# TensorE's order in a slot of the attention: scores, then the product with values, then a piece of the output product

## The chip, the cores and the metric

The kernel runs on one core of one Trainium2 chip. The metric is the time of one execution in device microseconds (us). A core has a matrix engine (TensorE, PE in the profile), a vector engine (DVE), a scalar engine (ACT), a general one (GpSimd, POOL in the profile), a queue engine (SyncE, SP) and 16 DMA engines that all queues share. Each engine works through its own list of instructions in order and meets the others only at semaphores.

## The reference

A cross-attention block and a gated low-rank feed-forward, on inputs of 2 batches, all in float32:

```python
def _L0_xattn_ref(latents, context, Wq, Wk, Wv, Wo, q_norm_w, k_norm_w):
    kv = jnp.concatenate([context, latents], axis=1)        # 1024 + 512 = 1536 keys
    q, k, v = latents @ Wq, kv @ Wk, kv @ Wv                 # 32 query heads, 8 key heads, 128 wide
    q, k = rms_norm(q, q_norm_w), rms_norm(k, k_norm_w)
    scores = jnp.einsum('bhgqd,bhkd->bhgqk', qg, k) * scale  # groups of 4 query heads
    probs = jax.nn.softmax(scores, axis=-1)
    out = jnp.einsum('bhgqk,bhkd->bhgqd', probs, v)
    return out @ Wo                                          # (2, 512, 4096) @ (4096, 1024)

x = x + _L0_xattn_ref(_layernorm(x), ctx, Wq, Wk, Wv, Wo, q_norm_w, k_norm_w)
x = x + _L0_ffn_ref(_layernorm(x), A, B, Wr)                 # top 16 of 64 experts, rank 16
```

## The kernel before, in words

Three stages follow one another in time: the projections (`projections`, to about 980 us), the attention with the output product (`attention`, about 980 to 2490 us) and the feed-forward (`experts`, to the end). Every product of two float32 matrices is made of three matmuls in the type fp32r: each operand is split into a high and a low part, and high x high, high x low and low x high are added up in PSUM (`split_matmul`, lines 49 to 53).

**Slots.** The attention is written as one long list of slots; each engine has its own loop over the same slots (`run(k)`), k counts the 8 key heads and a ninth pass that only drains. One pass has 96 slots: 2 batches x 4 query heads x 12 tiles. What an engine does in slot s belongs to tile s minus a lag, so that the stages of different tiles overlap. TensorE's loop (lines 985 to 1037) does up to three things in a slot:
- *Scores.* One of the three 512-column chunks of keys for 128 queries, three matmuls into the bank group `ps_s` (lines 987 to 1000, lag 12). Two groups of three banks alternate. Before a chunk is written, the rows of two turns before must have been read for the last time by DVE (`s_lo`, line 997).
- *A piece of the output product* (`wo_part`, lines 1002 to 1021). A unit is 12 matmuls into the bank `ps_m`, cut into parts of 3, 3, 2, 2 and 2 that go to five successive slots; the sixth has none. A unit's first part waits until DVE has added the unit before to the result (`s_add`), and the first unit of a batch also for `o_lo` of the last head. The first pieces come in slot 82 of the first pass.
- *The product with values* (lines 1023 to 1035, lag 31). For one tile of 128 keys, three matmuls into the bank `ps_o`, accumulated over the 12 tiles of a head. It waits for POOL's copy of the tile (`s_clo`, line 1031) and, at the first tile of a head, until ACT has copied `ps_o` out (`s_oraw`). It ends with `s_pv`.

**What the other engines do.** DVE takes maxima of the scores (line 1150), makes their negative (1179), the reciprocal of the sum (1160) and the low half of the probabilities in f16 (1142), in two pieces, the second of which comes only behind the maxima of the next rows; it also adds finished units of the output product (1174). ACT makes the exponentials (1094), the high half (1104), and at a head's end copies `ps_o` to `oraw` (1089) and makes `o_hi` (1113). SP sends both halves through DMA transposes into `pt16` (line 908). POOL turns a transposed tile into fp32r, high half (950) and low half (952); line 947 lets it begin only when the product with values of two tiles before is done, since `pt_hi` and `pt_lo` have two buffers, and at a head's first tile it waits for the transposes (lines 943 to 946). Further POOL makes `o_lo` once a head (958) and splits the pieces of Wo (968, 971). ACT's queue also fetches queries, keys, values and the raw pieces of Wo.

In the last rows of a half (the fourth head's last 128 queries) the chunks of the scores are taken in the order 1, 2, 0 (`chunks`, line 819), elsewhere 0, 1, 2. In the ninth pass there are no scores after slot 11; some units of the output product are packed into three slots with 4 matmuls each (`END_SLOTS`), and the layer norm of the feed-forward begins on DVE and ACT beside the last products with values.

Of the kernel before, what the change touches and what calls it, by code (L numbers as in the profile page):

```python
# [26 lines left out]
NB = 2  # L27
# [8 lines left out]
GRP = HEADS // KVH  # L36
QT = SQ // P
KT = SK // P
# [10 lines left out]
def split_matmul(nc, out, w_hi, w_lo, x_hi, x_lo, start, stop):  # L49

    nc.tensor.matmul(out, w_hi, x_hi, start=start, stop=False)  # L51
    nc.tensor.matmul(out, w_hi, x_lo, start=False, stop=False)  # L52
    return nc.tensor.matmul(out, w_lo, x_hi, start=False, stop=stop)  # L53
# [652 lines left out]
def attention(nc, stores, loads, wo, x, wr_t, acc, ident, p16, stage, hgw, norm, s_wr):  # L706
# [6 lines left out]
    HB = NB * GRP  # L713
# [11 lines left out]
    LAG_V = LAG_S + 19  # L725
# [10 lines left out]
    V_CHUNK = loads.VT  # L736

    with ExitStack() as ctx:
# [3 lines left out]
        def sem(name):  # L742
            return ctx.enter_context(nc.semaphore(name))

        k_hi, k_lo, q_hi, q_lo, v_hi, v_lo = loads.k_hi, loads.k_lo, loads.q_hi, loads.q_lo, loads.v_hi, loads.v_lo
        pt_hi, pt_lo, o_lo = loads.pt_hi, loads.pt_lo, loads.o_lo
# [12 lines left out]
        ps_o = ctx.enter_context(nc.psum_tensor("ps_o", [P, SQ], F32))  # L759
# [17 lines left out]
        s_chi = sem("b_chi")  # L777
        s_clo = sem("b_clo")
        s_pv = sem("b_pv")
        s_oraw = sem("b_oraw")  # L780
# [10 lines left out]
        def exists(k, y):  # L791

            return not (isinstance(k, int) and (k == 0 and y < 0 or k == KVH and y >= 0))

        def tiles(k, y):

            return k * BODY + (BODY + y + 1)

        def tops(k, t, each=1):

            return k * (each * TOPS) + each * (TOPS + t + 1)
# [5 lines left out]
        def heads(k, n):  # L807

            return k * HB + (HB + n + 1)
# [5 lines left out]
        def splits(k, i):  # L815

            return k * (2 * GRP) + (2 * GRP + i + 1)

        def chunks(n, i):


            return (1, 2, 0) if n % GRP == GRP - 1 and i == QT - 1 else (0, 1, 2)
# [22 lines left out]
        def wo_part(k, s):  # L845


            places = END_SLOTS if isinstance(k, int) and k == KVH else WO_SLOTS
            if s not in places:
                return None  # L850
            back, b, u, z0, z1 = places[s]
            if isinstance(k, int) and k == 0 and back:
                return None
            return (b * N_WO + u) - back * NB * N_WO, b, u, z0, z1
# [7 lines left out]
        def last_units(k):  # L862
            return isinstance(k, int) and k == KVH
# [8 lines left out]
        def shared(k, y):  # L872

            return last_units(k) and y >= -KT

        def slots(k):
            return range(LAST + 1 if last_units(k) else BODY)
# [12 lines left out]
        def stores_done(eng):  # L890
            for sem, count in stores:
                eng.wait_ge(sem, count)

        @block.sync
        def _(sp):
            sp.sem_inc(s_wst, 32 * GRP)
            for r in range(2):
                sp.sem_inc(s_thi[r], 8 * TOPS)
                sp.sem_inc(s_tlo[r], 8 * TOPS)

            def turn(k, t, half, ready, done):

                n, i = t // QT, t % QT
                sp.wait_ge((s_chi, s_clo)[half], tiles(k, (n - 2) * KT + KT - 1))
                sp.sem_inc(s_carry, 1)
                sp.wait_ge(ready, tops(k, t, 2))
                sp.sem_inc(s_carry, 1)
                sp.dma_start(pt16[:, n % 2, half * KT:(half + 1) * KT, i * P:(i + 1) * P],
                             p16[:, t % 2, half, :], transpose=True).then_inc(done[t % 2], 16)

            def run(k):
                for s in slots(k):
                    t = at(k, s, LAG_THI, NCH)
                    if t is not None:
                        turn(k, t, 0, s_hi, s_thi)
                    t = at(k, s, LAG_TLO, NCH)
                    if t is not None:
                        turn(k, t, 1, s_lo, s_tlo)

            stores_done(sp)  # L920
            sp.dma_start(acc[:, :, :], x.rearrange("(t p) d -> p t d", p=P)).then_inc(s_acc, 16)
            run(0)
            for k in range(1, KVH + 1):
                run(k)
            sp.wait_ge(s_clo, tiles(KVH, -1))
            sp.dma_start(hgw[:, 0, :].rearrange("p (j n) -> p j n", j=DC),
                         wr_t.rearrange("(j p) n -> p j n", p=P)).then_inc(s_wr, 16)
# [50 lines left out]
        @block.tensor  # L978
        def _(pe):
            pe.sem_inc(s_score, BODY)  # L980
            pe.sem_inc(s_pv, BODY)
            pe.sem_inc(s_wo, NB * N_WO)
            stores_done(pe)

            def run(k):
                for s in slots(k):
                    y = s - LAG_S
                    if exists(k, y):
                        n, e = y // KT, y % KT
                        i, t = e // NCH, y // NCH  # L990
                        c = chunks(n, i)[e % NCH]
                        b, r = n % HB // GRP, n % 2
                        if e == 0:
                            pe.wait_ge(loads.s_q[r], k * (16 * HB) + 32 * (n // 2 + 1))
                        if i == 0 and n % GRP == 0:
                            pe.wait_ge(loads.s_k[c], k * (32 * NB) + 32 * (n // GRP + 1))
                        pe.wait_ge(s_lo, tops(k, t - 2, 2) - (1 if c == 0 else 0))
                        ks, qs = k_hi[:, loads.key_place(b, c), :], slice(i * P, (i + 1) * P)
                        split_matmul(nc, ps_s[:, t % 2, c, :], q_hi[:, r, qs], q_lo[:, r, qs],
                                     ks, k_lo[:, loads.key_place(b, c), :], True, True).then_inc(s_score, 1)  # L1000

                    if wo_part(k, s):
                        v, b, u, z0, z1 = wo_part(k, s)
                        if z0 == 0:
                            if u == 0:
                                pe.wait_ge(s_olo, heads(k, v // N_WO * GRP + GRP - 1))
                            if b == 0 and u % GRP == 0:
                                back = 0 if v >= 0 else 1
                                pe.wait_ge(s_wlo, splits(k, u + GRP - 1 - back * 2 * GRP))
                            if alternate(k, b) and u == 1:  # L1010
                                pe.wait_ge(s_oraw, heads(k, -1))
                            else:
                                pe.wait_ge(s_add, units(k, v - 1 - (1 if alternate(k, b) and u > 1 else 0)))
                        qs, ws = slice(u % GRP * P, (u % GRP + 1) * P), slice(u // GRP * CW, (u // GRP + 1) * CW)
                        for z in range(z0, z1):
                            h = z // 3
                            o_half, w_half = ((o_hi(b, h), wo_hi), (o_lo[:, b, h, :], wo_hi), (o_hi(b, h), wo_lo))[z % 3]
                            last = nc.tensor.matmul(wo_bank(k, b, u), o_half[:, qs], w_half[:, h, ws],  # L1018
                                                    start=z == 0, stop=z == NP - 1)
                        if z1 == NP:  # L1020
                            last.then_inc(s_wo, 1)

                    y = s - LAG_V
                    if exists(k, y):
                        n, j = y // KT, y % KT
                        b = n % HB // GRP
                        if n % GRP == 0 and j % V_CHUNK == 0:
                            pe.wait_ge(loads.s_v[j // V_CHUNK], k * (32 * NB) + 32 * (n // GRP + 1))
                        if j == 0:
                            pe.wait_ge(s_oraw, heads(k, n - 1))  # L1030
                        pe.wait_ge(s_clo, tiles(k, y))
                        if shared(k, y):
                            pe.wait_ge(s_chi, tiles(k, y))
                        split_matmul(nc, ps_o[:, :], v_hi[:, j, :], v_lo[:, j, :],
                                     pt_hi[:, y % 2, :], pt_lo[:, y % 2, :], j == 0, j == KT - 1).then_inc(s_pv, 1)
                    if last_units(k) and s in SPREAD_AT:
                        norm.spread_tensor(pe, SPREAD_AT[s], yn, ps_s[:, 0, 0:2, :])

            run(0)
            for k in range(1, KVH + 1):  # L1040
                run(k)
# [489 lines left out]
```

## Time and profile before

| | |
|---|---|
| median of 3 runs | 2696.05 us (2688.57 to 2704.45) |
| the profiled execution: its own time, its span | 2702.25 us, 2700.5 us |
| PE busy (matmuls) | 2592.3 us, 96% |
| PE's weight loads | 2097.8 us, 78% |
| DVE, ACT, POOL busy | 1616.7 (60%), 1215.9 (45%), 1512.6 us (56%) |
| mean granted clock of TensorE | 0.987 |
| DMA: moved, share in the attention | 472.35 MB; 9 tenths or more in nearly every slice |

The profile is of one execution. A busy share is the time in which an engine has an instruction in hand; the end of a matmul is modelled, and matmuls overlap, so the distance of two starts tells more than the duration of one (a matmul shows 0.39 us, while one starts every 0.23 us). In the rows `x2` means two instructions merged into one row; the number in brackets at the end is the time for which the engine had been idle before the instruction, and what ended that. The times of rows are microseconds from the start of the span.

### The profile page before, as it was taken

The page shows a single profiled execution, that of the slowest core. Times are in us where ns is not written, and L with a number is a line of the kernel's source. Part 1 is how long each engine was busy: PE and PEld are TensorE (multiplying, and loading weights), DVE is VectorE, ACT ScalarE, POOL GpSimd, SP SyncE. Part 2 cuts the span into 40 slices and gives each one's busy share as a digit, 9 for nine tenths or more (in the row PEclk, how much of TensorE's full clock was granted, in tenths as well). Part 3 has the DMA queues.
Part 4 walks back from the last instruction along what each step waited for, and adds up shares of the span by engine and source line. Part 5 has one row for each costly group of instructions (what it writes and reads, how often), then busy time and mean ns, then how long its engine had stood idle before and what let it go on. Part 6 is the DMA issues. An engine that isn't in the chain of part 4 may idle for free. (4 is left out here: it accounts for less than half of the span.)

```text
span 2700.5 us, 36400 instructions
## 1 busy us (share of the span) xinstructions
PE 2592.3 (96%) x11392; PEld 2097.8 (78%) x11392; DVE 1616.7 (60%) x2785; ACT 1215.9 (45%) x1908; POOL 1512.6 (56%) x1860
## 2 busy tenths in 40 slices
PE   7999999899999978999999999999999999998999
PEld 5888888688888856788787787887877787876777
DVE  6421244553124457777777777777877777874642
ACT  3211122221112246666666666666666666662210
POOL 4210555531045507877768778778787787783411
PEclk9999999899999989999999999999999999999999
DMA  6443555554346669999999999999999999992411
GB/s 210 133 133 99 159 170 181 187 153 129 101 141 187 210 177 191 217 203 210 205 190 226 203 213 202 215 204 224 191 221 205 205 215 205 204 198 51 137 51 39
DMA packets 1084535, 472.35 MB, mean 175 GB/s; under 512 B 817088, under 2 KB 1005504, under 8 KB 1084352
## 3 DMA queue, kind: packets, MB, share of 16 engines
q1 hardware_dynamic: 859808, 285.55, 53.4%
q10 hardware_dynamic: 224544, 184.60, 22.4%
q8 instruction: 86, 1.41, 0.2%
q14 instruction: 97, 0.79, 0.1%
HBM read 180.62 MB, written 88.08 MB: 100 GB/s over the span
## 5 line engine op out<-in xcount | busy, mean ns | idle before, releaser
L950 POOL TENSOR_SCALAR arena_a<-pt 128x512 fp32r<-128x512 f16 x756 | 467.6, 619 | 398.2 <-PE ps_o L53 303.0
L1150 DVE TENSOR_REDUCE mx<-ps_s 128x1 f32<-128x512 f32 x768 | 527.2, 688 | 269.5 <-PE ps_s L53 266.8
L1094 ACT ACTIVATE ps_s<-ps_s,nm 128x1536 f32<-128x1536 f32 x256 | 387.9, 1515 | 357.2 <-DVE nm L1179 357.2
L1142 DVE SCALAR_TENSOR_TENSOR rows<-ps_s,ri,rows 128x512 f16<-128x512 f32 (+1 forms) x512 | 517.3, 1010 | 37.2 <-DMA pt<-rows 20.4
L952 POOL TENSOR_SCALAR arena_b<-pt 128x512 fp32r<-128x512 f16 x768 | 475.0, 618 | 8.1 <-PE ps_o L53 7.8
L1104 ACT ACTIVATE rows<-ps_s,ri 128x512 f16<-128x512 f32 (+1 forms) x512 | 432.8, 898 | 97.3 <-DVE ri L1160 97.3
L217 POOL TENSOR_SCALAR w_hi<-stage_a 128x2048 fp32r<-128x2048 f32 x46 | 90.2, 1960 | 563.2 <-PE ps_u L53 522.2
L51 PE MATMUL ps_s<-arena_a,arena_b 128*128 128x512 f32 x768 | 309.2, 403 | 39.4 <-DVE rows L1142 30.2
L51 PE MATMUL ps_o<-arena_a 128*128 128x512 f32 x768 | 305.8, 398 | 19.1 <-POOL arena_b L952 16.6
L51 PE MATMUL ps_u<-w_hi,kvx_hi 128*128 128x512 f32 x768 | 306.6, 399 | 2.8 <-DVE e_lo L513 2.8
L53 PE MATMUL ps_s<-arena_a,arena_b 128*128 128x512 f32 x768 | 305.7, 398 | 0.0
L52 PE MATMUL ps_o<-arena_b,arena_a 128*128 128x512 f32 x768 | 303.6, 395 | 0.0
L52 PE MATMUL ps_s<-arena_a,arena_b 128*128 128x512 f32 x768 | 303.4, 395 | 0.0
L53 PE MATMUL ps_o<-arena_a 128*128 128x512 f32 x768 | 301.8, 393 | 0.0
L53 PE MATMUL ps_u<-w_hi,kvx_lo 128*128 128x512 f32 x768 | 300.2, 391 | 0.0
L52 PE MATMUL ps_u<-w_lo,kvx_hi 128*128 128x512 f32 x768 | 299.3, 390 | 0.0
L474 DVE TENSOR_REDUCE ss<-sq 128x4 f32<-128x512 f32 x112 | 76.7, 685 | 347.5 <-ACT sq L366 347.5
L366 ACT ACTIVATE sq<-ps_u 128x512 f32<-128x512 f32 x112 | 67.0, 598 | 385.3 <-PE ps_u L53 385.3
L1018 PE MATMUL ps_m<-wo_hi,arena_b 128*128 128x512 f32 x624 | 225.6, 394 | 1.9 <-DVE acc L1174 1.7
L51 PE MATMUL ps_u<-w_hi,arena_a 128*128 128x512 f32 x512 | 205.4, 401 | 19.4 <-DVE arena_b L465 13.0
L51 PEld LDWEIGHTS ps_s<-arena_a,arena_b 128*128 128x128 f32 x768 | 146.1, 190 | 92.4 <-DVE rows L1142 43.8
L219 POOL TENSOR_TENSOR w_lo<-stage_a,w_hi 128x2048 fp32r<-128x2048 f32 x46 | 212.0, 4609 | 3.8
(147 smaller groups left out, 4425.7 us busy)
## 6 DMA issues: line engine op xcount, KB each, us to landing
stage_a<-in_w_kvq SPq DMA_DIRECT2D x48, 1024.0 KB, 5.7
q_hi_s<-e_hi ACTq DMA_DIRECT2D x64, 256.0 KB, 2.4
q_lo_s<-e_lo ACTq DMA_DIRECT2D x64, 256.0 KB, 2.8
w_raw<-in_wo ACTq DMA_DIRECT2D x64, 256.0 KB, 4.0
arena_b<-q_hi_s ACTq DMA_DIRECT2D x62, 256.0 KB, 3.5
arena_b<-q_lo_s ACTq DMA_DIRECT2D x62, 256.0 KB, 4.4
k_hi_s<-e_hi ACTq DMA_DIRECT2D x48, 256.0 KB, 2.4
k_lo_s<-e_lo ACTq DMA_DIRECT2D x48, 256.0 KB, 2.8
```

The source lines that it names most:

```text
L51: nc.tensor.matmul(out, w_hi, x_hi, start=start, stop=False)
L52: nc.tensor.matmul(out, w_hi, x_lo, start=False, stop=False)
L53: return nc.tensor.matmul(out, w_lo, x_hi, start=False, stop=stop)
L217: nc.gpsimd.tensor_scalar(hi, raw, 1.0, 1.0, ALU.mult, ALU.mult).then_inc(s_hi, 1)
L219: nc.gpsimd.tensor_tensor(lo, raw, hi.bitcast(F32), ALU.subtract).then_inc(s_lo, 1)
L950: nc.gpsimd.tensor_scalar(pt_hi[:, y % 2, :], pt16[:, n % 2, j, :], 1.0, 1.0, ALU.mult, ALU.mult).then_inc(s_chi, 1)
L952: nc.gpsimd.tensor_scalar(pt_lo[:, y % 2, :], pt16[:, n % 2, KT + j, :], 1.0, 1.0, ALU.mult, ALU.mult).then_inc(s_clo, 1)
L1018: last = nc.tensor.matmul(wo_bank(k, b, u), o_half[:, qs], w_half[:, h, ws], start=z == 0, stop=z == NP - 1)
L1094: nc.scalar.activation(whole, whole, ACT.Exp, bias=nm[:, t % 2:t % 2 + 1], accum_out=rs[:, t % 2, 0:1]).then_inc(s_exp, 1)
L1104: nc.scalar.activation(p16[:, t % 2, 0, part.start * CW:part.stop * CW], ps_s[:, t % 2, part, :].rearrange("p c q -> p (c q)"), ACT.Copy, ...
L1142: nc.vector.scalar_tensor_tensor(p16[:, t % 2, 1, part.start * CW:part.stop * CW], ps_s[:, t % 2, part, :].rearrange("p c q -> p (c q)"), ...
L1150: nc.vector.reduce_max(mx[:, t % 2, i:i + 1], ps_s[:, t % 2, chunks(t // QT, t % QT)[i], :], AX.X)\
```

## The change

In TensorE's loop the block of the product with values moves ahead of the block of the output product. The text of both blocks, their waits and their signals stay as they are. The order in a slot was: scores, piece of the output product, product with values; it becomes: scores, product with values, piece of the output product.

```diff
--- before.py
+++ after.py
@@ -999,6 +999,19 @@
                         split_matmul(nc, ps_s[:, t % 2, c, :], q_hi[:, r, qs], q_lo[:, r, qs],
                                      ks, k_lo[:, loads.key_place(b, c), :], True, True).then_inc(s_score, 1)
 
+                    y = s - LAG_V
+                    if exists(k, y):
+                        n, j = y // KT, y % KT
+                        b = n % HB // GRP
+                        if n % GRP == 0 and j % V_CHUNK == 0:
+                            pe.wait_ge(loads.s_v[j // V_CHUNK], k * (32 * NB) + 32 * (n // GRP + 1))
+                        if j == 0:
+                            pe.wait_ge(s_oraw, heads(k, n - 1))
+                        pe.wait_ge(s_clo, tiles(k, y))
+                        if shared(k, y):
+                            pe.wait_ge(s_chi, tiles(k, y))
+                        split_matmul(nc, ps_o[:, :], v_hi[:, j, :], v_lo[:, j, :],
+                                     pt_hi[:, y % 2, :], pt_lo[:, y % 2, :], j == 0, j == KT - 1).then_inc(s_pv, 1)
                     if wo_part(k, s):
                         v, b, u, z0, z1 = wo_part(k, s)
                         if z0 == 0:
@@ -1020,19 +1033,6 @@
                         if z1 == NP:
                             last.then_inc(s_wo, 1)
 
-                    y = s - LAG_V
-                    if exists(k, y):
...
-                        split_matmul(nc, ps_o[:, :], v_hi[:, j, :], v_lo[:, j, :],
-                                     pt_hi[:, y % 2, :], pt_lo[:, y % 2, :], j == 0, j == KT - 1).then_inc(s_pv, 1)
                     if last_units(k) and s in SPREAD_AT:
                         norm.spread_tensor(pe, SPREAD_AT[s], yn, ps_s[:, 0, 0:2, :])
```

## Rows read from the trace of the kernel before

**Rows 1.** Waits of PE, 1110 to 2430 us: us in total, times, longest.
```profile
PE ps_s L51 <- DVE rows L1142: 19.9, 19, 1.8
PE ps_o L51 <- POOL arena_b L952: 3.8, 3, 2.9
PE ps_s L51 <- DMA arena_a<-k_lo_s: 3.3, 1, 3.3
```

**Rows 2.** Windows: PE, PEld, DVE, ACT, POOL busy; clock, DMA share, GB/s.
```profile
1110.00:2430.00 1320.00, 1292.82 (x5576) 1048.69 (x5576) 1032.27 (x1743) 878.02 (x1278) 1014.54 (x1572) 1.00 1.03 207
```

**Rows 3.** Timeline of PE, 1541.88 to 1544.19 us: start, duration, engine, line, tiles.
```profile
1541.88 0.40 PE L53 MATMUL ps_s<-arena_a,arena_b 128*128 128x512 f32 x1
1542.12 0.39 PE L51 MATMUL ps_o<-arena_a 128*128 128x512 f32 x1
...
1542.58 0.39 PE L53 MATMUL ps_o<-arena_a 128*128 128x512 f32 x1
1542.81 0.39 PE L51 MATMUL ps_s<-arena_a,arena_b 128*128 128x512 f32 x1
...
1543.26 0.39 PE L53 MATMUL ps_s<-arena_a,arena_b 128*128 128x512 f32 x1
1543.49 0.62 PE L1018 MATMUL ps_m<-wo_hi,arena_b 128*128 128x512 f32 x2
1543.95 0.40 PE L1018 MATMUL ps_m<-wo_lo,arena_b 128*128 128x512 f32 x1
1544.19 0.39 PE L51 MATMUL ps_o<-arena_a 128*128 128x512 f32 x1
```

**Rows 4.** Timeline of PE: two of the scores that wait 1.00 us.
```profile
1429.11 0.50 PE L51 MATMUL ps_s<-arena_a,arena_b 128*128 128x512 f32 x1 [1.00 <-DVE rows L1142]
...
1519.18 0.50 PE L51 MATMUL ps_s<-arena_a,arena_b 128*128 128x512 f32 x1 [0.99 <-DVE rows L1142]
```

**Rows 5.** Timeline of ACT and POOL at a head's end, 1537 to 1544 us.
```profile
1537.94 0.60 ACT L1089 ACTIVATE oraw<-ps_o 128x512 f32<-128x512 f32 x1 [0.45 <-PE ps_o L53]
...
1539.93 0.62 POOL L950 TENSOR_SCALAR arena_a<-pt 128x512 fp32r<-128x512 f16 x1 [0.63 <-PE ps_o L53]
1540.00 0.64 ACT L1113 ACTIVATE o_rest<-oraw 128x512 fp32r<-128x512 f32 x1
...
1542.94 0.62 POOL L952 TENSOR_SCALAR arena_b<-pt 128x512 fp32r<-128x512 f16 x1
```

**Rows 6.** Timeline of PE and POOL at two heads' first tiles, transposes late.
```profile
1653.59 0.47 PE L51 MATMUL ps_o<-arena_a 128*128 128x512 f32 x1 [2.93 <-POOL arena_b L952]
...
2216.96 0.62 POOL L952 TENSOR_SCALAR arena_b<-pt 128x512 fp32r<-128x512 f16 x1
2217.72 0.47 PE L51 MATMUL ps_o<-arena_a 128*128 128x512 f32 x1
```

**Rows 7.** Timeline of POOL and PE around a split of Wo, 1510 to 1516 us.
```profile
1510.78 0.62 POOL L950 TENSOR_SCALAR arena_a<-pt 128x512 fp32r<-128x512 f16 x1 [0.87 <-PE ps_o L53]
...
1514.48 0.62 POOL L952 TENSOR_SCALAR arena_b<-pt 128x512 fp32r<-128x512 f16 x1
...
1515.49 0.39 PE L51 MATMUL ps_o<-arena_a 128*128 128x512 f32 x1
```

**Rows 8.** Waits of POOL, 1110 to 2430 us, the row for transposes.
```profile
POOL arena_a L950 <- DMA pt<-rows: 10.6, 6, 3.3
```

**Rows 9.** A usual head: last transpose's issue (SP), time to landing, first V.
```profile
1531.56 907.71 SPq L908 DMA_TRANSPOSE pt<-rows  x321
...
pt<-rows SPq DMA_TRANSPOSE x1, 4.0
...
1538.89 0.39 PE L51 MATMUL ps_o<-arena_a 128*128 128x512 f32 x1
```

**Rows 10.** Timeline of DVE and PE: adding a unit; a unit waiting for it.
```profile
1542.44 0.68 DVE L1174 TENSOR_TENSOR acc<-acc,ps_m 128x512 f32<-128x512 f32 x1
...
2437.86 0.73 PE L1018 MATMUL ps_m<-wo_hi,arena_b 128*128 128x512 f32 x2 [1.73 <-DVE acc L1174]
```

More of the change, by code:

```diff
@@ L1021, in run @@
                             last.then_inc(s_wo, 1)
-                    y = s - LAG_V
-                    if exists(k, y):
[L1025 to L1033, printed above, removed]
-                        split_matmul(nc, ps_o[:, :], v_hi[:, j, :], v_lo[:, j, :],
-                                     pt_hi[:, y % 2, :], pt_lo[:, y % 2, :], j == 0, j == KT - 1).then_inc(s_pv, 1)
                     if last_units(k) and s in SPREAD_AT:
```

## Prediction

> **What bounds the kernel now.** I read the waits of TensorE first, over the stretch in which the attention runs with all three of its products (1110 to 2430 us). The reader is to see how little there is: 19.9 us for DVE, 3.8 us for POOL's copies, 3.3 us for one load of keys [rows 1], 27 us in 1320. The windows view of the stretch says the same: PE busy 1292.82 us, granted clock 1.00, POOL busy 1014.54 us (77%), DMA share 1.03 [rows 2]. PE works without a break and the DMA engines are full. Then PE in order of time: one matmul starts every 0.22 to 0.24 us [rows 3]. The change touches no count, so this floor stays: it can only move time in or out of the 27 us, or alter the spacing.
>
> Most waits have a cause that the order in the slot can't reach. A score that waits 1.00 us for DVE's second low half comes back once in about 90 us (1429.11 to 1519.18; 15 times in the stretch, so 15 of the 19.9 us), at the last rows of each group of four heads, whose chunks are taken in another order [rows 4]. It follows *both* the output piece and the product with values of the slot before, so it finds the same work done in either order.
>
> **The change, part by part.** A slot issues three score matmuls (S), up to three of the output product (W) and three with values (V). Over six slots W counts 3, 3, 2, 2, 2 and 0; I call the slots A to F. Nothing is added or removed. In A and B V starts 3 x 0.23 = 0.69 us earlier and in C, D, E 2 x 0.23 = 0.46 us earlier, in F not at all; W starts 0.69 us later in A to E. S doesn't move. No DMA is issued by PE, and no other queue's order changes.
>
> *The spacing.* Two neighbours are new, V to W and W to S. In the rows, what follows decides: S to V 0.24 (1541.88 to 1542.12), W to V 0.24 (1543.95 to 1544.19), V to S 0.23, S to W 0.23 [rows 3]. V keeps one arrival a slot, now from S. So I take 0 for the new ones. Bounds: each of the two may be 0.01 off to either side (the rows are rounded to that) in about 600 slots, -12 to +12 us; the value nearest to the rows is 0. In sentences the rest can do without: the Trainium skill (TensorE: Matmul & The Clock Gate, Back-to-back issue gap) gives an isolated warm matmul a gap of N/2.4 + 2.5 ns, by which 512 columns take 216 ns whatever stands before them; the rows show some 0.23 us, a little longer. By the page as by the rows this term is 0.
>
> *V's wait for POOL.* POOL copies a tile in two halves, 0.62 us each, after V of two slots before is done. When V really waits it starts 0.14 us after the copy's end: the second half ended at 2216.96 + 0.62 = 2217.58, V came at 2217.72 [rows 6]. The slack of every slot changes by how much earlier its release comes less how much earlier V wants it: A +0.46 - 0.69 = -0.23, B 0 - 0.69 = -0.69, C and D 0.69 - 0.46 = +0.23, E 0, F +0.46. The tight places, worked out:
> - After o_lo. The copy at 1539.93 is released by V of slot D (POOL had idled 0.63, so it moves by the whole 0.46); behind its two halves, at 1541.1, comes o_lo, and behind that the next copy, whose second half ended at 1542.94 + 0.62 = 1543.56 [rows 5]; V of slot A at 1544.19 [rows 3]: slack 0.63. After: 0.63 + 0.46 - 0.69 = 0.40. This needs o_hi in time: it ended at 1540.00 + 0.64 = 1540.64, and must be there when POOL is, now 1541.1 - 0.46 = 1540.6. ACT's copy of ps_o had waited 0.45 us for V [rows 5], so it and what follows on ACT come 0.45 earlier; o_hi is there at 1540.19. 0.40 is over 0.14: no wait.
> - After a split of Wo. V of slot D at 1515.49, the copy's second half ended at 1514.48 + 0.62 = 1515.10: slack 0.39, the smallest there is in undisturbed slots. The copy ahead of the split began at 1510.78 after 0.87 us of idling for V of slot A [rows 7], so all of POOL's chain moves 0.69 earlier: 0.39 + 0.69 - 0.46 = 0.62. It gains.
> - Slot B loses most. Its tile is copied right behind slot A's, until 1543.56 + 1.2 = 1544.8; its V comes 9 matmuls after A's, at 1544.19 + 2.07 = 1546.3: slack 1.5, and at the least 1.5 - 0.69 = 0.8. So no regular slot begins to wait, and none of them waited before: 0 us. If POOL's chain after o_lo did not move at all, slot A would wait 0.14 - (0.63 - 0.69) = 0.20 us in three heads of four, 45 times, 9 us: the price if that cover is gone.
>
> *First tiles of a head.* Here POOL waits for the DMA transposes, whose time hangs on the scores and does not move. Six times in the stretch they were last, 10.6 us of POOL's idling [rows 8]. Before, the W of slot D ran under such a wait; after, V comes first, the wait begins 0.46 us sooner, and W comes behind it. PE's wait grows by 0.46 us wherever it is already there: in the three waits of [rows 1], of which the longest ended at 1653.59, and at 2217.72, where V's first matmul shows 0.47 instead of 0.39 and has no slack [rows 6]. That is 4 x 0.46 = 1.84 us. Elsewhere there is room: the last transpose of a usual head is issued at 1531.56 and lands in 4.0 us, at 1535.56, and V could start 1.2 us of copying and 0.14 later, at 1536.9. It started at 1538.89 [rows 9]: 2.0 us of room, 1.5 with V 0.46 us earlier. The first five heads are late too, but have no W yet: 0. Two of the six with a slack between may cost 0.1 each: +0.2. Bounds of this part: 0 (the transposes fall otherwise) and 0.46 for all of 57 heads, 26 us.
>
> *W's own waits.* DVE adds a finished unit at 1542.44 [rows 10]; its last W started 7 matmuls (1.6 us) before V of slot F at 1542.12 [rows 3], at 1540.5, and ended 0.4 later, 1540.9. It now ends 0.69 later, at 1541.6, still ahead of DVE, which has its low half to finish. The next unit's first W comes 0.69 us later too, so it finds more slack. 0.
>
> *The tail.* At 2437.86 W waited 1.73 us for DVE's add [rows 10], with three V behind it. Now V (0.69 us) runs inside that wait, but V is then held at its end by ACT's layer norm, whose chain begins with the last unit's add, and that add hangs on W, which stays where it was. Between -0.7 and 0; I take 0.
>
> **Sum.** 0 + 0 + 1.84 + 0.2 + 0 + 0 = +2.0 us. The profiled execution: its span 2700.5 in a time of 2702.25, so 2704.3 for such a one. It was 6 us above the median of the three runs, 2696.05, and those lie between 2688.57 and 2704.45; from the median, 2698. What a measurement can tell from no change is 0.5%, 13.5 us.
>
> **Rivals.**
> 1. *The cover under the late transposes was worth more.* Mechanism: with DMA share 1.03 the transposes of each head's last rows land later than the 4.0 us above, and V, now first in slot D, waits where W had stood. For: the engines are full [rows 2] and it takes only one step in one queue. Against: a usual head has 1.5 us left. It decides from a landing time of some 5.5 us on in most heads. Price 0.46 x 57 = 26 us: 2722. Half of the heads: 2709. Chance 6%.
> 2. *Earlier V releases POOL and ACT sooner, and waits vanish.* V's end opens POOL's next copy, ACT's copy of ps_o and through it the next high half and its transpose, 0.45 us earlier. If all of PE's waits for POOL went, -3.8; with DVE's irregular ones (19.9 - 15 x 1.00 = 4.9) and the key load's 3.3 as well -12; with all the regular 15 too -27: 2669. For: with 27 us of waits a few of them hang on transposes. Against: the ones seen are late by microseconds, not by 0.45, and the regular ones stand behind both V and W. Chance of some gain beyond 0.5%: 5%. In a sentence by itself: the Trainium skill (Perfetto Trace Analysis, Optimization Strategy) asks to find what blocks the busiest engine and to make that dependency start sooner, which by its rule speaks for this rival; the waits of PE for POOL in the stretch are 3.8 us in all.
> 3. *The spacing.* A new neighbour costs 0.01 more or less: +12 or -12, 2710 or 2686. Chance 7%, both signs alike.
> 4. *The change does nothing that shows*, as the stalls fall by chance from run to run: 2696, inside the forecast's band.
>
> **How the numbers follow.** My forecast (with rival 4) has 82%: 2698, its own range 2690 to 2706, from the scatter of the runs, 8 us either side. Rival 1 reaches 2709 to 2722, rival 2 down to 2669, rival 3 from 2686 to 2710. The range 2688 to 2709 leaves less than 2 in 10 out. Faster by over 0.5% (under 2682.6): 0.05. Slower (over 2709.5): 0.06. Within: 0.89.
>
> **What would show it.** Right: in the same stretch PE's waits for POOL are some 6 us (3.8 + 2.0), those for DVE near 20, the 1.00 us waits come back every 90 us, POOL's smallest regular slack is about 0.4 in slots A and D, and the spacing into W and S is 0.23. Wrong: waits of 0.1 to 0.3 us for POOL at every fourth tile of a head (the cover after o_lo is gone); waits for POOL at most heads' first tile (rival 1); DVE's and POOL's waits gone (rival 2); a distance of the 1.00 us waits that in undisturbed stretches is not 90 us (rival 3).

## The result: 0.8% slower, and where the profile shows it

The median of the changed kernel is 2716.09 us (2708.09 to 2722.96, 7 runs), that of the kernel before beside it 2696.25 us (2688.57 to 2704.45, 7 runs); the ratio is 1.0077, 95% interval 1.0055 to 1.0099. The forecast was 2698, with a range to 2709. Built again and timed in ten runs each, the two give 2710.90 against 2701.43 (below, `c_after` and `c_before`), so the loss is better put as 10 to 20 us than as one number.

The profiled execution of the changed kernel took 2713.68 us, its span is 2711.9. Its page opens so:

```profile
span 2711.9 us, 36400 instructions
PE 2594.6 (96%) x11392; PEld 2094.6 (77%) x11392; DVE 1625.8 (60%) x2785; ACT 1215.0 (45%) x1908; POOL 1512.6 (56%) x1860
```

Nothing is more or fewer, and no engine is busier by more than 10 us. The two spans differ by 11.4 us, and the first thing to do is to see which stage holds them. The first score of the attention and the first matmul of the feed-forward (`ps_g`), kernel before:

```profile
981.80 0.77 PE L51 MATMUL ps_s<-arena_a,arena_b 128*128 128x512 f32 x1 [4.28 <-DMA q_lo_s<-e_lo]
2491.97 0.69 PE L51 MATMUL ps_g<-arena_a,wr_hi 128*64 128x512 f32 x1 [2.43 <-DVE wr_lo L1417]
```

The changed kernel:

```profile
991.58 0.77 PE L51 MATMUL ps_s<-arena_a,arena_b 128*128 128x512 f32 x1 [4.28 <-DMA q_lo_s<-e_lo]
2503.03 0.53 PE L51 MATMUL ps_g<-arena_a,wr_hi 128*64 128x512 f32 x1 [2.43 <-DVE wr_lo L1417]
```

That is a trap. The attention took 1510.17 us before and 1511.45 after, and 9.8 of the 11.4 us lie in the projections, whose code is the same in both. One profile of each would clear the change. Further profiles tell otherwise: the kernel before, built again, reached its first score at 993.02 and needed 1502.68 us for the attention; the changed one, again, 991.35 and 1518.43. The projections end anywhere between 981.8 and 995.2 us whatever the order in the attention, and the first profile of before had luck there and none in the attention. So medians decide how much is lost, and the rows of the attention what is lost. A stretch that leaves the projections out tells the pairs apart: between the starts of slot 30 in the third and in the sixteenth half (a half is 48 slots, half a pass) lie 1181.4 and 1175.6 us in the two profiles of before, 1186.7 and 1190.5 in the two of the changed kernel.

Waits of the changed kernel, 1110 to 2430 us (waiting engine, tile, line, what it waited for; us, times, longest); they answer to [rows 1, 8]:

```profile
PE ps_s L51 <- DVE rows L1142: 25.8, 22, 2.3
PE ps_o L51 <- POOL arena_b L952: 4.9, 5, 1.8
DVE rows L1142 <- DMA pt<-rows: 32.3, 12, 4.2
POOL arena_a L950 <- DMA pt<-rows: 44.3, 33, 3.4
```

PE's waits for POOL are what the prediction said they would be within 1 us. Those for DVE have grown from 19.9 to 25.8 us, and with fewer of the regular 1.00 us ones in this stretch (14 instead of 15): the irregular part went from 4.9 to 11.6. Behind it stands a row that the prediction never read: DVE, making the low half of the probabilities, waits for the DMA transpose that must have read the buffer `rows` before it is written again. In the kernel before that row is

```profile
DVE rows L1142 <- DMA pt<-rows: 18.6, 10, 3.6
```

PE's waits for DVE in the second profiles, the kernel before and then the changed one:

```profile
PE ps_s L51 <- DVE rows L1142: 15.9, 18, 1.1
PE ps_s L51 <- DVE rows L1142: 30.9, 24, 3.4
```

**The chain, in one half of a pass.** The changed kernel, in order of time (start, duration; in brackets the idle time before and what ended it; `SPq` and `ACTq` rows are issues of DMAs; the row without a time is the DMA view of one moment, and gives the time in us from issue to landing of that transpose):

```profile
2384.87 0.39 PE L51 MATMUL ps_s<-arena_a,arena_b 128*128 128x512 f32 x1
2386.03 3.14 SPq L908 DMA_TRANSPOSE pt<-rows  x1
2387.08 0.36 ACTq L687 DMA_DIRECT2D arena_a<-v_hi_s  x1
2387.47 0.47 ACTq L687 DMA_DIRECT2D arena_a<-v_lo_s  x1
2387.97 0.62 ACTq L1079 DMA_DIRECT2D w_raw<-in_wo  x1
pt<-rows SPq DMA_TRANSPOSE x1, 11.4
2397.52 0.75 DVE L1142 SCALAR_TENSOR_TENSOR rows<-ps_s,ri,rows 128x512 f16<-128x512 f32 x1 [4.16 <-DMA pt<-rows]
2398.42 0.47 PE L51 MATMUL ps_s<-arena_a,arena_b 128*128 128x512 f32 x1 [2.31 <-DVE rows L1142]
```

2384.87 is the first score of slot 30 of a half (I count from the half's start). V of slot 30 uses the last values of the half before; its end, `s_pv`, frees the third chunk of `v_hi` and `v_lo`, and ACT, which stands at that wait in its list (`fetch`, m = 2, in slot 32), issues the load of the new chunk. Slot 30 has two W. With V ahead of them the load goes out 2.2 us after the slot's start; before it was 2.67. A transpose had been issued 1.16 us after the slot's start and lands 11.4 us later; DVE waits for it 4.16 us, and PE, at slot 36, 2.31 us for DVE. A half of the kernel before, in which it went well:

```profile
1740.49 0.40 PE L51 MATMUL ps_s<-arena_a,arena_b 128*128 128x512 f32 x1
1742.13 2.44 SPq L908 DMA_TRANSPOSE pt<-rows  x1
1743.17 0.34 ACTq L687 DMA_DIRECT2D arena_a<-v_hi_s  x1
1743.54 1.05 ACTq L687 DMA_DIRECT2D arena_a<-v_lo_s  x1
pt<-rows SPq DMA_TRANSPOSE x1, 5.9
```

It does not always go well there either. Of the 14 halves from 1190 us on, DVE waits for this transpose in 8 before and in 12 after, by up to 3.6 and 4.2 us, and PE's score of slot 36 waits behind it in 4 (1.76, 0.17, 1.76, 1.29: 5.0 us) and in 8 (1.89, 0.77, 1.34, 0.75, 1.61, 1.52, 1.36, 2.31: 11.6 us). In the second profiles it is 1.9 us in 4 halves and 16.6 in 10. That points at one place in 48 slots; the experiments test it.

### The profile page after: what moved, and what is told of

The parts are those of the page before. It is cut to its first block and busy times, and to the rows that moved or that the text cites. A ratio compares the mean times of both kernels' runs of the same rounds, so it can differ in the third digit from the quotient of the medians.

```text
span 2711.9 us, 36400 instructions
## 1 busy us (share of the span) xinstructions
PE 2594.6 (96%) x11392; PEld 2094.6 (77%) x11392; DVE 1625.8 (60%) x2785; ACT 1215.0 (45%) x1908; POOL 1512.6 (56%) x1860
## 5 line engine op out<-in xcount | busy, mean ns | idle before, releaser
L51 PE MATMUL ps_o<-arena_a 128*128 128x512 f32 x768 | 302.8, 394 | 18.1 <-POOL arena_b L952 15.4
L219 POOL TENSOR_TENSOR w_lo<-stage_a,w_hi 128x2048 fp32r<-128x2048 f32 x46 | 212.5, 4619 | 3.8
```

The lines of the kernel that those rows point to most:

```text
L219: nc.gpsimd.tensor_tensor(lo, raw, hi.bitcast(F32), ALU.subtract).then_inc(s_lo, 1)
```

## The experiments

Every kernel was run on one chip beside the kernel before; the ratio is to that, with its 95% interval. The median of the kernel before was 2699.11 us beside the first four, 2699.28 beside the next four and 2698.26 beside the last two. Theory P says that the loss is chance in the projections, Q that the order costs in the attention; L and C, defined where they first stand, divide Q.

**1. Where is it?** `c_before` and `c_after` are the two kernels built again. In the two others the order is chosen at build time by

```diff
+order = (with_values, output_piece) if k >= KVH // 2 else (output_piece, with_values)
+for part in order:
+    part()
```

which is `x_late` (new order from the fifth pass on); `x_tail` has `k == KVH` (the ninth pass only).

> The kernel before, unchanged, built once more. In the two profiles the first score of the attention starts at 981.80 us (before) and 991.58 us (after), so 9.8 of the 11.4 us between the spans lie in the projections, whose code is the same. Theory P (the stage before the attention is bistable: DVE's small tensor_scalar instructions are held up by POOL's long tensor_tensor, and a shift of 0.25 us decides): a new build may fall either way, first score near 982 or near 992 us, and the time may differ from before by up to 10 us. Theory Q (the changed order costs in the attention): 2696 +- 3 us, no difference.

> The changed kernel, unchanged, built once more. Theory Q: 2716 +- 4 us (+20). Theory P: anywhere between 2698 and 2716, first score at 982 to 992 us; the attention from its first score to the last output piece is 1 to 3 us longer than in the kernel before, whatever the total.

> The changed order in passes 4 to 8 alone, the old one in passes 0 to 3. Theory Q: half of the loss, +10 us (2706), all of it in the second half of the attention. Theory P: +1 us in the attention, and the projections at 982 or 992.

> The changed order in the ninth pass alone (after the last new head). Theory Q, as a loss spread over the attention: 0 to +1 us. As a loss of the tail: +20. Theory P: 0 in the attention, between -0.7 and 0 in the tail, and the projections either way.

| kernel | median us (runs) | ratio, interval |
|---|---|---|
| c_before | 2701.43 (10) | 0.9991, 0.9972 to 1.0010 |
| c_after | 2710.90 (10) | 1.0048, 1.0029 to 1.0066 |
| x_late | 2708.73 (10) | 1.0024, 1.0010 to 1.0039 |
| x_tail | 2695.47 (8) | 0.9988, 0.9969 to 1.0007 |

The loss is real (c_after's interval lies above 1), part of it is there when half of the passes have the new order, and the tail has no part that shows. How large the part in `x_late` is stays loose: half by the ratios (1.0024 of 1.0048), more by the medians (9.6 us of 11.8). Its own profile divides more clearly: PE's waits at slot 36 are 0.6 us in the six halves of the old order and 4.3 in the eight of the new. `c_after` came below the 2712 to 2720 that Q had expected. P falls as the cause of the whole, though it explains the first pair of spans. A small share of it is not excluded: with one profile of each kernel, the projections' end (981.8 to 995.2 us in the twelve) can't be averaged.

**2. Which slots?** The only thing in the rows that had got worse stood behind slot 30. So the new order in slot 30 alone, and everywhere but there (`HALF` is 48, `LAG_V` 31):

```diff
+order = (with_values, output_piece) if s % HALF == LAG_V - 1 else (output_piece, with_values)
```

for `x_only30`, with `!=` for `x_but30`. The other pair leaves TensorE's order alone and moves the third load of values from slot 32 to slot 34, in the kernel before (`b_load34`) and in the changed one (`a_load34`):

```diff
-if s == start + LAG_V - KT + (m + 1) * V_CHUNK + (0, 2, 1)[m]:
+if s == start + LAG_V - KT + (m + 1) * V_CHUNK + (0, 2, 3)[m]:
```

> The old order everywhere but in slot 30 of each half pass (one slot in 48), where the product with values comes first. That slot ends tile 11, for which ACT's third load of values waits: in the traces it is issued 2.67 us after the slot's first score before, 2.2 us after. Theory L (the earlier load overtakes a transpose that is in flight, DVE then waits for it and the score for DVE): the load at 2.2 us, PE's waits for DVE in the attention rise from 17 to 20 us to 25 to 32, and the time by 7 to 11 us: 2706 to 2710. Theory C (lost cover, the step of the prediction): one slot that isn't a head's first tile does nothing, 2699 +- 3.

> The new order everywhere but in slot 30 of each half pass, where the old one stays. Theory L: the load goes back to 2.67 us, PE's waits for DVE to 17 to 20 us; what is left is the spacing (89.9 instead of 89.6 us for an undisturbed half, 4 us in all): 2703. Theory C: 39 of 40 slots are as in the changed kernel: 2711 to 2716.

> The kernel before, with the third load of values fetched in slot 34 instead of slot 32 of a half (its first use is in slot 39). Theory L: the transposes are rid of it, PE's waits for DVE fall to the 15 regular ones (15 to 17 us): 2694 to 2697, 2 to 5 us under before. If the load only moves its collision to the next transposes: no change, 2699.

> The changed kernel, with the third load of values fetched in slot 34 of a half. Theory L: the load's time no longer hangs on the order in slot 30, so it comes out as b_load34 plus the spacing of 4 us: 2698 to 2703. Theory C: no gain against the changed kernel, 2711 to 2716.

| kernel | median us | ratio, interval | DVE waits for transposes, 1110 to 2430 |
|---|---|---|---|
| x_only30 | 2711.64 | 1.0053, 1.0030 to 1.0076 | 29.6 us |
| x_but30 | 2701.69 | 1.0012, 0.9990 to 1.0035 | 18.0 us |
| b_load34 | 2698.07 | 0.9987, 0.9974 to 1.0000 | 2.2 us |
| a_load34 | 2699.72 | 0.9995, 0.9981 to 1.0009 | 7.1 us |

All four have 10 runs. One slot in 48 brings +12.4 us over the median of before, as much as the whole change in `c_after` (+11.8); the 47 others together bring +2.4, with an interval from below nothing to some 9 us (1.0035). With the load out of the way the order of TensorE costs 1.7 us between the two medians. Two expectations were missed: `x_only30`'s profile, taken in the fastest of its ten runs, shows PE's waits for DVE at 22.5 us instead of 25 to 32, and `b_load34` was to be 2 to 5 us under before and is 1.2. The rows of the two, PE's and DVE's waits in the stretch, changed kernel with the load moved:

```profile
PE ps_s L51 <- DVE rows L1142: 16.2, 18, 1.0
PE ps_o L51 <- POOL arena_b L952: 8.6, 8, 2.4
DVE rows L1142 <- DMA pt<-rows: 7.1, 5, 1.8
```

Little but the regular waits is left of the first row. Neither kernel is clearly faster than the one before: `b_load34` has 15.0 us of PE's waits for DVE, but the kernel before had 15.9 in its second profile, and waits for POOL and for a load of keys are 6.5 and 4.7 us in it (3.8 and 3.3 before).

**3. The time of the load, or its slot? And which load?** Moving the load by two slots changes more than its time, and behind it in ACT's queue the raw piece of Wo had also come earlier (3.1 us after slot 30's start instead of 3.9). So two kernels keep every load in its slot and add one wait on ACT to the changed kernel. `a_hold` makes the load of values late again (2.78 us) and lets the piece of Wo follow (some 4.2 us):

```diff
 act.wait_ge(s_pv, tiles(k, start - KT + (m + 1) * V_CHUNK - 1))
+if m == loads.NV - 1:
+    act.wait_ge(s_score, tiles(k, start + LAG_V - LAG_S))
 loads.value(act, k, b, m)
```

`a_holdw` leaves the load of values early (2.2 us) and only holds the piece of Wo (3.4 us, of the 3.9 that it had before):

```diff
 loads.value(act, k, b, m)
+if m == loads.NV - 1:
+    act.wait_ge(s_pv, tiles(k, start))
```

> The changed kernel, with one wait more on ACT ahead of the third load of values in slot 32: it also waits for the scores of slot 31, so that it should be issued some 2.9 us after the first score of slot 30 starts instead of 2.2 (before: 2.67). Everything else keeps its slot, the raw Wo piece behind it follows at some 3.8. Theory L (the earlier issue of these loads makes the transpose in flight land late, in slot 30's half, and that is the loss): the loss goes, 2699 to 2702, ratio 0.999 to 1.002, and PE's waits for DVE's low half in the attention fall to the regular ones and a few more, 15 to 19 us in all. Rival (the move to slot 34 helped for another reason, by keeping the loads away from slot 32 altogether, or the loss is TensorE's order in itself): 2707 to 2713, ratio 1.003 to 1.005, waits 25 us and more. A wait added to ACT could also cost a little of its own, as what is queued behind it there (the exponential of the next rows) starts later: up to 15 times 0.3 us.

> The changed kernel, with one wait more on ACT behind the third load of values in slot 32 and ahead of the raw Wo piece: it waits for the product with values of slot 31, so that the load of values keeps its early time (2.2 us after the first score of slot 30) and only the raw Wo piece comes later, some 3.7 us instead of 3.1 (before: 3.9). If it is the load of values that holds the transpose up: the loss stays, 2708 to 2713, ratio 1.003 to 1.005, PE's waits for DVE's low half 24 us and more. If it is the raw Wo piece: the loss goes, 2699 to 2702, ratio 0.999 to 1.002. If both have a part: between, some 2705.

`a_hold`: 2700.17 us (12 runs), 1.0012, 0.9993 to 1.0031. `a_holdw`: 2716.20 us (8 runs), 1.0063, 1.0038 to 1.0088. The load of values decides: between these two kernels 0.56 us of its issue time go with 16 us. `a_holdw` came out slower than expected (2708 to 2713). The same half in the two traces, one in which they differ much. `a_hold` (the wait for DVE at slot 36 is gone, PE has no row with a bracket there):

```profile
2369.60 0.39 PE L51 MATMUL ps_s<-arena_a,arena_b 128*128 128x512 f32 x1
2370.79 3.08 SPq L908 DMA_TRANSPOSE pt<-rows  x1
2372.37 0.33 ACTq L687 DMA_DIRECT2D arena_a<-v_hi_s  x1
pt<-rows SPq DMA_TRANSPOSE x1, 8.0
2378.90 0.75 DVE L1144 SCALAR_TENSOR_TENSOR rows<-ps_s,ri,rows 128x512 f16<-128x512 f32 x1 [0.81 <-DMA pt<-rows]
```

`a_holdw`:

```profile
2392.02 0.39 PE L51 MATMUL ps_s<-arena_a,arena_b 128*128 128x512 f32 x1
2393.04 3.50 SPq L908 DMA_TRANSPOSE pt<-rows  x1
2394.23 0.34 ACTq L687 DMA_DIRECT2D arena_a<-v_hi_s  x1
pt<-rows SPq DMA_TRANSPOSE x1, 11.5
2404.59 0.75 DVE L1144 SCALAR_TENSOR_TENSOR rows<-ps_s,ri,rows 128x512 f16<-128x512 f32 x1 [4.08 <-DMA pt<-rows]
2405.49 0.76 PE L51 MATMUL ps_s<-arena_a,arena_b 128*128 128x512 f32 x1 [2.23 <-DVE rows L1144]
```

This half is not the usual size of it. Over the 14 halves of each profile, by the time of the load (us after the start of slot 30):

| load of values at | kernels | mean time of the transpose to landing, us | PE's waits at slot 36, us in all |
|---|---|---|---|
| 2.2 | after, c_after, x_only30, a_holdw | 9.7, 10.3, 9.3, 9.5 | 11.6, 16.6, 7.5, 10.4 |
| 2.7 | before, c_before, x_tail, x_but30 | 8.7, 8.4, 8.4, 8.9 | 5.0, 1.9, 0.8, 3.1 |
| 2.8 | a_hold | 7.9 | 0.15 |
| slot 34 | b_load34, a_load34 | 6.0, 7.0 | 0, 0 |

Single halves overlap (6.5 to 9.3 us in `a_hold`, 7.2 to 11.7 in `a_holdw`), the means and the waits do not: the earlier the load, the later the transpose and the longer PE waits, in either order of TensorE. The piece of Wo has a place near slot 30 only in every second half. In the seven halves without it the transpose landed in 7.8 us in `a_hold` and 9.3 in `a_holdw`, with 0 and 3.7 us of PE's waits, so the load of values does it by itself. In the halves with the piece a share of the piece is not excluded: it went at 4.2 us in one kernel and 3.4 in the other. PE's waits for DVE in the whole stretch are 15.4 us in `a_hold` and 26.7 in `a_holdw`, DVE's for transposes 10.0 and 33.3. Not all of the loss is placed by this: the rows with 2.2 us have on average 9 us more at slot 36 than those with 2.7, of 10 to 20 lost.

The place and its larger part of the price are shown by these runs; the mechanism between load and transpose is not. In both kernels the load is issued while SP is still busy with the transpose's issue (3.08 and 3.50 us long in the rows above); 1.50 us of that issue were still to come in `a_hold` and 2.31 in `a_holdw`. The Trainium skill (DMA: Bandwidth & Descriptors, Queues, rings and completion order) has each DMA engine go round the queues that have work for it, a packet at a time; by that rule a load that starts earlier takes turns from more of the transpose. The trace agrees in the sign, 7.9 us against 9.5 as means. Why 0.56 us earlier makes 1.6 us of landing time, and up to 3.5 in one half, stays open; it wasn't tried.

## Why the prediction was wrong, point by point

**The step that failed** is one term, put at nothing in one sentence: "No DMA is issued by PE, and no other queue's order changes", and with it, under the first tiles, that the transposes' time "hangs on the scores and does not move". The order in the queues did stay. But I followed `s_pv` only to POOL's copies and to ACT's copy of `ps_o`, not to its third reader, ACT's load of values, and so a DMA was issued 0.45 us earlier in each half, beside a transpose. That slot alone cost 12.4 us (`x_only30`), and with the load held back the loss was gone (`a_hold`, 2700.17 us). The views that would have told were at hand: the wait of DVE for transposes, 18.6 us in ten times, stood in the trace of before, as did 2.67 us between slot 30's start and the load. DVE isn't what bounds the kernel, but its low half is what the scores wait for.

**Rival 1** (late transposes) had the right resource, full DMA engines, and a size of the right order, but another chain: it had V wait for POOL at a head's first tile, at 0.46 us each. PE's waits for POOL rose only from 3.8 to 4.9 us. It was given 6%, and the case "slower by over 0.5%" the same.

**Rival 2** had the right cause, that an earlier V opens other things sooner, with the wrong sign: I counted only waits that could vanish. An earlier release also starts a transfer earlier, and here, with a DMA share of 1.03 [rows 2], that was not free.

**Spacing (rival 3).** I took 0. The regular wait that follows the second row of [rows 4] in the kernel before is

```profile
1608.82 0.50 PE L51 MATMUL ps_s<-arena_a,arena_b 128*128 128x512 f32 x1 [1.00 <-DVE rows L1142]
```

89.64 us behind it. Two of the changed kernel:

```profile
1706.94 0.50 PE L51 MATMUL ps_s<-arena_a,arena_b 128*128 128x512 f32 x1 [1.02 <-DVE rows L1142]
1796.80 0.50 PE L51 MATMUL ps_s<-arena_a,arena_b 128*128 128x512 f32 x1 [1.02 <-DVE rows L1142]
```

89.86 us. In undisturbed halves it is 89.63 in the old order and in most kernels of the new one 89.69 to 89.90, some 0.2 us more in a half, in 15.5 halves +3 us. In `x_but30` it is 90.1, so the term may be twice as large. Means over the starts of 110 to 680 pairs, 1150 to 2420 us, tell where from. Within a score the two distances grew from 0.2290 and 0.2281 to 0.2332 and 0.2314, within V they fell from 0.2316 and 0.2311 to 0.2291 and 0.2289, and the three neighbours between the blocks went from 0.6927 together to 0.6941: 0.0075 - 0.0047 + 0.0014 = 0.004 us a slot, and 40 slots of a half have a W. So it is the block that follows W that runs a little longer, and scores pay more for it than V. The step was to look only at the pairs that are new, in rows rounded to 0.01. The size, +3, is about what was left in `x_but30` (+2.4) and between the two kernels with the load moved (+1.7), though neither interval shows that it is more than nothing.

**V's wait for POOL.** This held within 0.04 us at its tightest place. After `o_lo` the predicted slack of slot A was 0.40; here POOL's second half ended at 2369.30 + 0.62 = 2369.92 and V started 0.42 later:

```profile
2369.30 0.62 POOL L952 TENSOR_SCALAR arena_b<-pt 128x512 fp32r<-128x512 f16 x1
2370.34 0.39 PE L51 MATMUL ps_o<-arena_a 128*128 128x512 f32 x1
```

In 43 such slots of the stretch it was 0.41 to 0.44, behind a split of Wo mostly 0.54 to 0.63 (predicted 0.62), and no regular slot waits. One reading was a little off: the smallest slack of before was 0.36, in many slots, and not 0.39. POOL's idling for transposes rose from 10.6 us, 6 times, to 44.3, 33 times [rows 8]: it is ready sooner, and behind the room of the first tiles this costs PE nothing.

**First tiles.** Predicted +2.0 us; PE's waits for POOL were 3.8 and are 4.9 in the stretch, and between 3.2 and 8.6 in the other kernels of the new order, 6.3 and 6.5 in two of the old: which first tiles are late changes from profile to profile by more than the term.

**W's own waits and the tail.** In the stretch no W waits; in the tail the one of 1.73 us [rows 10] became

```profile
2449.65 0.73 PE L1031 MATMUL ps_m<-wo_hi,arena_b 128*128 128x512 f32 x2 [1.04 <-DVE acc L1174]
```

0.69 us less, the V that now runs inside it, and `x_tail`'s 0.9988 (0.9969 to 1.0007) can't tell that from nothing: neither step is contradicted.

**The sum, put right.** 12.4 us for slot 30 (`x_only30`) and 2.4 for all other slots (`x_but30`) are 14.8 us, between the 9.5 of `c_after` over `c_before` and the 19.8 of the first comparison. The prediction had 0 for the first term and 2.0 for the rest. Each of these medians is loose by several us.

**The scatter.** The forecast's own range came from the runs of before and fits them. But 5.0 of the 19.9 us of waits in [rows 1] stood behind slot 30, and I only counted them among what might vanish; they showed that this place was at its edge, where an earlier transfer can make them more.

## What to carry to other kernels

When a product is moved on the busiest engine, list every waiter of its semaphore, the DMA issues among them, and write down for each how much earlier it now goes and what is in flight then; "no queue's order changes" says nothing of time. Here, with the DMA engines full, a prefetch issued 0.45 us earlier was a cost, and moving it to slot 34, still ahead of its first use in slot 39, took the cost away; in a kernel of this kind try it later, or tied to an event that does not move with the order of the products. And compare stages, not spans: here the unchanged stage moved by more than the changed one in the two profiles at hand.

## What the runs showed of the hardware that I had not expected

- A transpose issued about 1 us after slot 30's start lands on average 7.9 us later with the load of values issued at 2.78 us (`a_hold`), 9.5 with it at 2.2 (`a_holdw`), and 6.0 with it in slot 34 (`b_load34`).
- The distance of two matmuls of the same size depends on what stands before them, 0.228 to 0.235 us as means over 110 to 680 pairs, at a granted clock of 1.00 [rows 2].
- In the projections DVE's small instructions are sometimes long beside POOL's. The kernel before, and below it the changed kernel, the same instructions of the same row block:

```profile
54.00 0.81 DVE L543 TENSOR_SCALAR rows<-rows,ln_mv_a,ln_r_a 128x1024 f32<-128x1024 f32 x1
55.44 1.18 DVE L477 TENSOR_SCALAR ss<-ss 128x4 f32<-128x4 f32 x1
56.67 4.61 POOL L219 TENSOR_TENSOR w_lo<-stage_a,w_hi 128x2048 fp32r<-128x2048 f32 x1
```

```profile
54.27 2.50 DVE L543 TENSOR_SCALAR rows<-rows,ln_mv_a,ln_r_a 128x1024 f32<-128x1024 f32 x1
57.40 3.82 DVE L477 TENSOR_SCALAR ss<-ss 128x4 f32<-128x4 f32 x1
56.31 4.88 POOL L219 TENSOR_TENSOR w_lo<-stage_a,w_hi 128x2048 fp32r<-128x2048 f32 x1
62.75 1.11 PE L281 MATMUL ps_t<-ident,kn 128*128 128x128 f32 x4 [2.66 <-DVE kn L485]
```

  The instruction on 128x4 elements, which takes 0.17 us elsewhere (at 47.97 us in the changed kernel, POOL idle), takes 1.18 us in one and 3.82 in the other, in which it started 1.09 us after POOL's L219; it ends with it (61.22 and 61.19), and PE waits for what follows. Such delays may be how the end of the projections scatters by 13 us. That, and that the two engines exclude each other there, is argued from these rows, not tested by a run.
